# Both similarity products ahead of the position entries, both gates first on ScalarE, fewer TensorE fillers

## The chip, the cores and the metric

The kernel runs as one launch on the eight cores of one Trainium2 chip. Each core works on one batch element, with a full copy of the weights; the cores exchange nothing. The metric is the device time of one execution, in microseconds, of the slowest core. A profiled execution gives for each core a span, from its first to its last instruction, and a time of its own that also holds what lies around the span.

## The reference, cut to what matters

The model layer has three stages: a slot attention over a long context (three rounds with a GRU), a self-attention over 64 tokens with 16 heads, and a feed-forward stage with 8 experts. The change touches the self-attention alone. Each head's similarities `sim` are used twice: as scores, and, through a sigmoid and a running sum, as positions at which a small table of position entries is read.

```python
def _cope(q, sim, pos_emb):
    G = jax.nn.sigmoid(sim)
    P = jnp.flip(jnp.cumsum(jnp.flip(G, axis=-1), axis=-1), axis=-1)
    P = jnp.minimum(P, T_MAX - 1)
    P_floor = jnp.floor(P)
    P_ceil_i = jnp.ceil(P).astype(jnp.int32)
    P_floor_i = P_floor.astype(jnp.int32)
    E = jnp.einsum('bnc,ct->bnt', q, pos_emb)
    E_ceil = jnp.take_along_axis(E, P_ceil_i, axis=-1)
    E_floor = jnp.take_along_axis(E, P_floor_i, axis=-1)
    w = P - P_floor
    return w * E_ceil + (1.0 - w) * E_floor
...
q, k, v = (to_heads(q), to_heads(k), to_heads(v))
sim = jnp.einsum('bid,bjd->bij', q, k) * scale
sim = sim + _cope(q, sim, pos_emb)
attn = jax.nn.softmax(sim, axis=-1)
out = jnp.einsum('bij,bjd->bid', attn, v)
out = out.reshape(B, h, N, d).transpose(0, 2, 1, 3).reshape(B, N, h * d)
return out @ Wout + b_out
```

## The kernel before, in words

The code is written engine by engine. Each engine runs its own list in the written order, and semaphores tie the lists together: `wait_ge` holds an engine, `then_inc` releases the others. No scheduler moves anything.

In the self-attention the 16 heads are laid out as 8 blocks `t` of two heads. A block's two heads lie on partitions 0 to 63 and 64 to 127. Blocks 0 to 3 are group 0, blocks 4 to 7 group 1, and nearly every step exists once for each group.

- TensorE makes the queries and keys (`project`, whose matmuls have line L656). ScalarE copies the queries out (L572), VectorE the keys (L1333).
- `sims(g)` (L894) then makes, for one group, 8 products for `SIM[g]` (bank 4 or 5) and 8 for `EP[g]` (bank 6 or 7), `EP` being the position entries `E` of the reference. Each is a product of a 64 by 64 corner of the array: the head on the lower partitions uses the lower rows and columns, the other head the upper ones. The loop puts a `SIM` product of one corner beside an `EP` product of the other corner, so that the two that run side by side write different banks. One semaphore, `sim_full`, says that both are made.
- ScalarE turns `SIM[g]` into gates by a tanh (`half_gates`, L577) and copies `EP[g]` into two tables (`both_tables`, L580 and L581). The gates of group 1 are scaled on ScalarE (L587), those of group 0 on VectorE (L1388).
- VectorE makes the positions: running sums (L1367), floors (L1375), a second scan (L1379), shifts (L1383), bit masks (L1359, L1364). It then reads the table in five rounds of `copy_predicated` (`shift_pick`, L1417), for both groups in each round, while ScalarE copies the table between rounds (`move`, L594). The semaphore `picked` counts these. After that come differences (L1430) and the four `neighbours` products (L1436, L1438).
- TensorE meanwhile makes the values (L907), runs fillers, and makes `REST` (L918, L919), which waits for a cast on ScalarE (`even_cast`, L602) and is read by `neighbours`. A filler is a matmul of a zero tile of 512 columns (`idle`, L663) whose result nobody reads. After more fillers it adds the picked entries and the neighbours into the scores: six products at L925 in the order `add_entry(0)`, `add_entry(1)`, `add_neighbours(0)` (two), `add_neighbours(1)` (two).
- The softmax starts on VectorE with `largest(0)` (L1443), which waits for the fourth of these six products, and `largest(1)`, which waits for the sixth. Exponentials on ScalarE (L608), the turning of the weights (L953), the products with the values (L964) and the output projection (L972) follow, and then the feed-forward stage (L1000 and after), which streams its expert weights by DMA.

Of the kernel before, what the change touches and what calls it, by code (L numbers as in the profile page):

```python
# [39 lines left out]
def perceiver_program(nc, d, shapes):  # L40

    N, D, M, H, DH, E, F = shapes
# [13 lines left out]
    with ExitStack() as ctx:  # L56
        def sb(name, shape, dt=F32):
            return ctx.enter_context(nc.sbuf_tensor(name, shape, dt))

        def sem(name):  # L60
            return ctx.enter_context(nc.semaphore(name))
# [92 lines left out]
        kT = sb("kT", [P, KC, N])  # L154
        pos_tab = sb("pos_tab", [P, N])
# [20 lines left out]
        def over(words, dt=F32):  # L176
            nonlocal base
            part = arena2[:, base:base + words]
            base += words
            return part if dt == F32 else part.bitcast(dt)  # L180
# [4 lines left out]
        qT = over(KN).rearrange("p (t n) -> p t n", t=KC)  # L185
# [35 lines left out]
        in_aqk, in_av, in_wo, in_pos, in_bo, in_gw = (  # L221
            sem(n) for n in ("in_aqk", "in_av", "in_wo", "in_pos", "in_bo", "in_gw"))
# [8 lines left out]
            a_done U_full upd_done uT_full u_hi u_lo  # L231
            r_full n_full z_full r_tanh z_tanh n_sum n_tanh
            h_turned x1b_done x_split_hi x_split_lo xT32_done q_proj k_proj v_proj q_taken k_taken v_taken
            sim_full gate_tanh gate_made pads_made tab_made moved picked up_done down_part cope_added
            logit_done p_exp p_done aT_full aT_done
            o_full y_full x3T_done logits_full e2_in e2_out
            even_cast rest_made up_full th_done sg_done hid_done hT_full hT_done down_done y_done mask_made step""".split()
# [6 lines left out]
         weighed, a_done, U_full, upd_done, uT_full, u_hi, u_lo,  # L244
         r_full, n_full, z_full, r_tanh, z_tanh, n_sum, n_tanh,
         h_turned, x1b_done, x_split_hi, x_split_lo, xT32_done, q_proj, k_proj, v_proj, q_taken, k_taken,
         v_taken, sim_full, gate_tanh, gate_made, pads_made, tab_made, moved, picked, up_done, down_part, cope_added,
         logit_done, p_exp, p_done, aT_full,
         aT_done, o_full, y_full, x3T_done, logits_full, e2_in, e2_out,
         even_cast, rest_made, up_full, th_done, sg_done, hid_done, hT_full, hT_done, down_done, y_done, mask_made, step) = (S[n] for n in names)  # L250
# [15 lines left out]
        HT4 = KC // 2  # L266
# [3 lines left out]
        SIM = [bank[:, 4 + g, 0:HN].rearrange("p (t n) -> p t n", n=N) for g in range(2)]  # L270
        EP = [bank[:, 6 + g, 0:HN].rearrange("p (t n) -> p t n", n=N) for g in range(2)]
# [160 lines left out]
        def _(act):  # L432
# [142 lines left out]
            def half_gates(g):  # L575
                act.wait_ge(sim_full, g + 1)
                act.activation(gate[:, hv[g]], SIM[g], ACT.Tanh, scale=0.5).then_inc(gate_tanh, 1)  # L577

            def both_tables(g):
                act.activation(tab[:, 0, hv[g], 0:N], EP[g], ACT.Copy)  # L580
                act.activation(tab[:, 1, hv[g], 0:N], EP[g], ACT.Copy).then_inc(tab_made, 1)  # L581

            half_gates(0)
            both_tables(0)
            half_gates(1)
            act.wait_ge(gate_tanh, 2)
            act.activation(gate[:, hv[1]], gate[:, hv[1]], ACT.Copy, bias=-0.5, scale=0.5).then_inc(gate_made, 1)  # L587
            both_tables(1)

            def move(g, i):  # L590
# [60 lines left out]
        def _(pe):  # L651
# [8 lines left out]
            def idle(b, n):  # L660

                for _ in range(n):
                    pe.matmul(bank[:, b, :], idle16[:, 0:P], idle16[:], start=True, stop=True)  # L663
# [215 lines left out]
            def project(w, out, g, done):  # L879
                for i, t in enumerate(range(g * HT4, (g + 1) * HT4)):  # L880
                    last = split(out[g][:, i * N:(i + 1) * N], lambda a, c: aqk16[:, w, a, c, t * P:(t + 1) * P],
                                 lambda b, c: xT16[:, b, c * N:(c + 1) * N], i == 0, i == HT4 - 1)
                last.then_inc(done, 1)

            def sims(g):

                pe.wait_ge(q_taken, g + 1)
                pe.wait_ge(k_taken, g + 1)
                for r0 in range(2):
                    for i in range(HT4):  # L890
                        t = g * HT4 + i
                        for out, r, mov in ((SIM[g], r0, kT[:, t]), (EP[g], 1 - r0, pos_tab[:])):
                            rows = slice(r * DH, (r + 1) * DH)
                            last = pe.matmul(out[rows, i], qT[rows, t], mov[rows], start=(i == 0), stop=(i == HT4 - 1))  # L894
                last.then_inc(sim_full, 1)

            for g in range(2):
                project(0, QP, g, q_proj)
                project(1, KP, g, k_proj)
            pe.wait_ge(in_pos, 16)  # L900
            sims(0)
            pe.wait_ge(xT32_done, 1)
            pe.wait_ge(in_av, 16)

            def values(c):
                for r in range(2):
                    last = pe.matmul(VP[r * N:(r + 1) * N], xT32[:, c * N:(c + 1) * N], av[:, c, r], start=(c == 0),  # L907
                                     stop=(c == C - 1))
                return last

            sims(1)
            values(0)
            values(C - 1).then_inc(v_proj, 1)

            idle(3, 22)

            pe.wait_ge(even_cast, 1)
            pe.matmul(REST, ident, pos, start=True, stop=False)  # L918
            pe.matmul(REST, ident, fr, start=False, stop=True).then_inc(rest_made, 1)  # L919
            idle(3, 2)  # L920
            pe.wait_ge(picked, 8)
            idle(3, 3)

            def into_scores(g, part, last=False):
                return pe.matmul(SIM[g].rearrange("p t n -> p (t n)"), ident, part, start=False, stop=last,  # L925
# [99 lines left out]
            for c in range(C):  # L1025
                for h in range(C):
                    last = pe.matmul(bank[h * N:(h + 1) * N, 6, 128:128 + E], x3T[:, c * N:(c + 1) * N], gw[:, c],
                                     start=(c == 0), stop=(c == C - 1))
# [548 lines left out]
```

## Time and profile before

| what | value |
| --- | --- |
| median of 3 runs | 131.14 us (122.14 to 131.32) |
| time of the profiled execution | 121.85 us |
| its span, slowest core (core 4) | 119.5 us |
| spans of the eight cores | 118.5 to 119.5 us |
| TensorE matmul busy | 107.7 us (90%), 1316 instructions |
| VectorE busy | 71.2 us (60%), 248 instructions |
| ScalarE busy | 55.4 us (46%), 173 instructions |
| GpSimd busy | 28.0 us (23%), 36 instructions |

The span is that of one execution; 121.85 us is its time on the clock by which the runs are timed. TensorE's share counts the fillers: 103 of its matmul records are fillers, with 27.7 us between them. One matmul of 32-bit data stands in the trace as two records, so that the 16 products of `sims(0)` are 32 records. A product's duration in a row holds its way through the array, so neighbours overlap; the pace is read from the starts.

### The profile page before, as it was taken

The page shows a single profiled execution, that of the slowest core. Times are in us where ns is not written, and L with a number is a line of the kernel's source. Part 1 is how long each engine was busy: PE and PEld are TensorE (multiplying, and loading weights), DVE is VectorE, ACT ScalarE, POOL GpSimd, SP SyncE. Part 2 cuts the span into 40 slices and gives each one's busy share as a digit, 9 for nine tenths or more (in the row PEclk, how much of TensorE's full clock was granted, in tenths as well). Part 3 has the DMA queues.
Part 4 walks back from the last instruction along what each step waited for, and adds up shares of the span by engine and source line. Part 5 has one row for each costly group of instructions (what it writes and reads, how often), then busy time and mean ns, then how long its engine had stood idle before and what let it go on. Part 6 is the DMA issues. An engine that isn't in the chain of part 4 may idle for free.

```text
span 119.5 us, 3272 instructions; the slowest of 8 cores (118.5 to 119.5 us)
## 1 busy us (share of the span) xinstructions
PE 107.7 (90%) x1316; PEld 69.3 (58%) x1316; DVE 71.2 (60%) x248; ACT 55.4 (46%) x173; POOL 28.0 (23%) x36
## 2 busy tenths in 40 slices
PE   5978989988896998969989998999899999999992
PEld 2556857667496854957634953456373335555581
DVE  5289597895559646595473369995533673323210
ACT  4017999991379933699500271722410123131320
POOL 4052087996030291304901000000001000000000
PEclk9999999999999999999999999999999999999999
DMA  3999999997000000000029999999999995000000
GB/s 60 227 289 258 347 374 335 313 304 312 8 5 0 5 0 0 5 0 5 0 58 396 336 271 307 339 333 299 347 322 354 335 339 195 1 0 5 3 0 22
DMA packets 4925, 21.24 MB, mean 178 GB/s; under 512 B 941, under 2 KB 1455, under 8 KB 3503
## 3 DMA queue, kind: packets, MB, share of 16 engines
q1 hardware_dynamic: 4623, 20.77, 53.6%
q10 hardware_dynamic: 288, 0.27, 0.7%
q8 instruction: 10, 0.16, 0.6%
q14 instruction: 4, 0.03, 0.1%
HBM read 20.97 MB, written 0.07 MB: 176 GB/s over the span
## 4 chain that ended last, share of the span: by engine, by line
PE 40%; issue 27%; DVE 19%; ACT 7%; POOL 5%; POOLq 1%; DVEq 0%
PE bank L1000 12%; PE bank L656 6%; PE bank L1019 6%; PE bank L663 6%; PE bank L813 4%; ACT aqk L445 2%; PE bank L1009 2%; POOL arena L392 2%; DVE e L1149 2%; DVE mx L1155 1%; DVE e L1202 1%; ACT e L495 1%; POOL A L385 1%; DVE arena L1279 1%; PE bank L747 1%
## 5 line engine op out<-in xcount | busy, mean ns | idle before, releaser
L663 PE MATMUL bank<-idle 128*128 128x512 f16 x103 | 27.7, 402 | 2.1 <-DVE idle L1082 1.2
L663 PEld LDWEIGHTS bank<-idle 128*128 128x128 f16 x103 | 10.1, 106 | 13.7 <-issue 4.9
L813 PE MATMUL bank<-arena,e 128*64 128x129 f32 x156 | 9.9, 276 | 2.2 <-DVE e L1202 2.2
L495 ACT ACTIVATE e<-e,shift,rinv 128x64 f32<-128x64 f32 x27 | 11.5, 429 | 0.4 <-DVE shift L1162 0.4
L360 POOL TENSOR_TENSOR aqk<-aqk 128x1024 f16<-128x1024 f32 x4 | 8.4, 2132 | 11.6 <-ACT aqk L487 5.9
L813 PEld LDWEIGHTS bank<-arena,e 128*64 128x64 f32 x156 | 8.5, 135 | 3.5 <-DVE e L1202 3.2
L353 POOL TENSOR_TENSOR ln_r<-ln_var,minus_half 128x1 f32<-128x1 f32 x3 | 1.7, 566 | 35.0 <-DVE ln_var L1063 35.0
L640 ACT ACTIVATE arena<-bank 128x256 f32<-128x256 f32 x8 | 3.1, 384 | 12.7 <-PE bank L1000 12.7
L1491 DVE SCALAR_TENSOR_TENSOR arena<-arena,bank 128x256 f32<-128x256 f32 x8 | 3.4, 420 | 9.0 <-ACT arena L640 9.0
L656 PE MATMUL bank<-q,arena 128*128 128x64 f16 x234 | 8.0, 193 | 0.7 <-DVE arena L1279 0.6
L656 PEld LDWEIGHTS bank<-q,arena 128*128 128x128 f16 x234 | 7.4, 98 | 1.8 <-DVE arena L1279 1.2
L656 PE MATMUL bank<-h,arena 128*128 128x64 f16 x144 | 6.4, 193 | 1.2 <-DVE h L1269 0.9
L1000 PE MATMUL bank<-gu_early,arena 128*64 128x512 f32 x32 | 7.3, 597 | 0.0
L656 PEld LDWEIGHTS bank<-h,arena 128*128 128x128 f16 x144 | 5.5, 98 | 2.6 <-DVE h L1269 1.9
L704 PE MATMUL bank<-arena 128*128 128x512 f32 (+1 forms) x16 | 5.6, 491 | 0.0
L495 ACT ACTIVATION_READ_ACCUMULATOR e<-e,shift,rinv 128x1 f32 x27 | 5.1, 189 | 0.0
L1019 PEld LDWEIGHTS bank<-dn_early,arena 128*64 128x64 f32 x64 | 3.8, 137 | 2.3 <-issue 2.3
L1279 DVE TENSOR_TENSOR arena<-bank,arena 128x512 f16<-128x512 f32 (+1 forms) x7 | 4.4, 646 | 1.2 <-ACT arena L440 1.2
L1508 DVE SCALAR_TENSOR_TENSOR arena<-arena,bank 128x256 f32<-128x256 f32 x8 | 3.8, 481 | 1.6 <-PE bank L1009 1.4
L1202 DVE TENSOR_TENSOR e<-e,rw 128x256 f32<-128x256 f32 (+2 forms) x12 | 4.5, 375 | 0.4
L633 ACT ACTIVATE arena<-bank 128x512 f32<-128x512 f32 (+1 forms) x5 | 2.6, 512 | 4.2 <-PE bank L1009 4.2
L445 ACT ACTIVATE aqk<-arena 128x256 f16<-128x256 f32 x11 | 4.4, 409 | 0.0
(203 smaller groups left out, 214.4 us busy)
## 6 DMA issues: line engine op xcount, KB each, us to landing
gu_early<-in_gu SPq DMA_DIRECT2D x4, 1024.0 KB, 11.6
aqk<-in_aqk SPq DMA_DIRECT2D x1, 2048.0 KB, 19.5
dn_early<-in_dn SPq DMA_DIRECT2D x4, 512.0 KB, 13.6
aqk<-in_gu SPq DMA_DIRECT2D x2, 1024.0 KB, 24.0
arena<-in_gu SPq DMA_DIRECT2D x2, 1024.0 KB, 26.1
arena<-in_ctx_main SPq DMA_DIRECT2D x3, 516.0 KB, 7.8
av<-in_av SPq DMA_DIRECT2D x1, 1024.0 KB, 21.4
wo<-in_wo SPq DMA_DIRECT2D x1, 1024.0 KB, 20.2
```

Source lines behind the costliest of these rows:

```text
L360: pool.tensor_tensor(aqk16[:, w, 1, c], aqk32[:, w, c], aqk16[:, w, 0, c], ALU.subtract).then_inc(aw_lo, 1)
L445: ins = act.activation(junk[:, t].rearrange("p (c n) -> p c n", c=C), X[:, t, :, 0:P], ACT.Square, accum_out=ms[:, t:t + 1])
L495: ins = act.activation(e32[:, t], e32[:, t], ACT.Exp, scale=rinv[:, t:t + 1], bias=shift[:, t:t + 1], accum_out=sm[:, t:t + 1])
L656: ins = pe.matmul(out, stat(a, c), mov(b, c), start=(first and i == 0), stop=(last and i == len(todo) - 1))
L663: pe.matmul(bank[:, b, :], idle16[:, 0:P], idle16[:], start=True, stop=True)
L704: last = pe.matmul(FOLD[e][part], wv[:, o, e * P:(e + 1) * P], wihT[:, o, g0:g1], start=(o == 0), stop=(o == C - 1))
L813: last = pe.matmul(U[c * N:(c + 1) * N], e32[:, t], X[:, t, c], start=(t == 0), stop=(t == MT - 1))
L1000: last = pe.matmul(UP[e % UPS][h * N:(h + 1) * N], x3T[:, c * N:(c + 1) * N], gu_of(e)[:, c, h].rearrange("p g n -> p (g n)"), start=(c == 0),
L1019: last = pe.matmul(OUT[c * N:(c + 1) * N], hidT[:, e % 4, j, h * N:(h + 1) * N], dn_of(e)[:, f, c], start=(e == 0 and f == 0), stop=(e == ...
L1202: dve.tensor_tensor(e32[:, t0:t1], e32[:, t0:t1], bc(rw[:, t0:t1]), ALU.mult).then_inc(a_done, 1)
L1279: dve.tensor_tensor(XT16[:, 1, :, t0 * P:t1 * P], XTP[g], XT16[:, 0, :, t0 * P:t1 * P], ALU.subtract).then_inc(XT_lo, 1)
L1508: dve.scalar_tensor_tensor(hid[:, k], sg[:, k], share[:, e:e + 1], UP[e % UPS][:, FH:2 * FH], ALU.mult, ALU.mult).then_inc(hid_done, 1)
```

## The change

`sims(g)` now makes the 8 products of `SIM[g]` alone, and a new `entries(g)` the 8 of `EP[g]`. Both use a new helper, `head_products`, whose loop takes a block's lower head and then its upper head, so that the two corners that run side by side write the same bank, on different partitions. The order on TensorE is `sims(0)`, `sims(1)`, `entries(0)`, `entries(1)`. `sim_full` now speaks of the similarities alone; a new semaphore `ep_full` speaks of the entries, and `both_tables` waits for it. ScalarE makes both gates and scales those of group 1 ahead of all four table copies. The 22 fillers before `REST` become 19. The wait for `picked` to reach 8, between two and three fillers behind `REST`, is gone together with the three fillers behind it.

```diff
@@ ScalarE
             def both_tables(g):
+                act.wait_ge(ep_full, g + 1)
                 act.activation(tab[:, 0, hv[g], 0:N], EP[g], ACT.Copy)
                 act.activation(tab[:, 1, hv[g], 0:N], EP[g], ACT.Copy).then_inc(tab_made, 1)
 
             half_gates(0)
-            both_tables(0)
             half_gates(1)
             act.wait_ge(gate_tanh, 2)
             act.activation(gate[:, hv[1]], gate[:, hv[1]], ACT.Copy, bias=-0.5, scale=0.5).then_inc(gate_made, 1)
+            both_tables(0)
             both_tables(1)
@@ TensorE
+            def head_products(g, out, mov_of):
+
+                for i in range(HT4):
+                    t = g * HT4 + i
+                    for r in range(2):
+                        rows = slice(r * DH, (r + 1) * DH)
+                        last = pe.matmul(out[rows, i], qT[rows, t], mov_of(t)[rows], start=(i == 0),
+                                         stop=(i == HT4 - 1))
+                return last
+
             def sims(g):
-
                 pe.wait_ge(q_taken, g + 1)
                 pe.wait_ge(k_taken, g + 1)
-                for r0 in range(2):
-                    for i in range(HT4):
-                        t = g * HT4 + i
-                        for out, r, mov in ((SIM[g], r0, kT[:, t]), (EP[g], 1 - r0, pos_tab[:])):
-                            rows = slice(r * DH, (r + 1) * DH)
-                            last = pe.matmul(out[rows, i], qT[rows, t], mov[rows], start=(i == 0), stop=(i == HT4 - 1))
-                last.then_inc(sim_full, 1)
+                head_products(g, SIM[g], lambda t: kT[:, t]).then_inc(sim_full, 1)
+
+            def entries(g):
+                pe.wait_ge(in_pos, 16)
+                head_products(g, EP[g], lambda t: pos_tab[:]).then_inc(ep_full, 1)
 
-            pe.wait_ge(in_pos, 16)
             sims(0)
+            sims(1)
+            entries(0)
             pe.wait_ge(xT32_done, 1)
             pe.wait_ge(in_av, 16)
...
-            sims(1)
+            entries(1)
             values(0)
             values(C - 1).then_inc(v_proj, 1)
 
-            idle(3, 22)
+            idle(3, 19)
 
             pe.wait_ge(even_cast, 1)
             pe.matmul(REST, ident, pos, start=True, stop=False)
             pe.matmul(REST, ident, fr, start=False, stop=True).then_inc(rest_made, 1)
             idle(3, 2)
-            pe.wait_ge(picked, 8)
-            idle(3, 3)
```

The built lists show it. This is TensorE's list of the kernel before, from the last pair of `sims(1)` to the softmax (`bank<-idle` is a filler; `arena` holds the queries and most tiles of this stage):

```order
L894 MATMUL bank<-kT,arena 64x64
L894 MATMUL bank<-pos_tab,arena 64x64
L907 MATMUL bank<-av,arena 64x512 x4
L663 MATMUL bank<-idle 128x512 x22
L918 MATMUL bank<-arena,const 128x512
L919 MATMUL bank<-arena,const 128x512
L663 MATMUL bank<-idle 128x512 x5
L925 MATMUL bank<-arena,const 128x256 x6
```

And the same place in the changed kernel, from the projections on:

```order
L657 MATMUL bank<-arena,aqk 128x64 x96
L892 MATMUL bank<-kT,arena 64x64 x16
L892 MATMUL bank<-pos_tab,arena 64x64 x16
L916 MATMUL bank<-av,arena 64x512 x4
L664 MATMUL bank<-idle 128x512 x19
L927 MATMUL bank<-arena,const 128x512
L928 MATMUL bank<-arena,const 128x512
L664 MATMUL bank<-idle 128x512 x2
L932 MATMUL bank<-arena,const 128x256 x6
```

All 16 similarity products now stand in one row ahead of the 16 entry products, and six fillers fewer stand between the values and the six products into the scores.

ScalarE's list, from the copies of the queries to the copy of the values, before:

```order
L572 ACTIVATE arena<-bank 128x256 x2
L577 ACTIVATE arena<-bank 128x256
L580 ACTIVATE arena<-bank 128x4x64
L581 ACTIVATE arena<-bank 128x4x64
L577 ACTIVATE arena<-bank 128x256
L587 ACTIVATE arena<-arena 128x256
L580 ACTIVATE arena<-bank 128x4x64
L581 ACTIVATE arena<-bank 128x4x64
L597 ACTIVATE arena<-bank 128x512
```

And now:

```order
L572 ACTIVATE arena<-bank 128x256 x2
L577 ACTIVATE arena<-bank 128x256 x2
L587 ACTIVATE arena<-arena 128x256
L581 ACTIVATE arena<-bank 128x4x64
L582 ACTIVATE arena<-bank 128x4x64
L581 ACTIVATE arena<-bank 128x4x64
L582 ACTIVATE arena<-bank 128x4x64
L598 ACTIVATE arena<-bank 128x512
```

The first pair of table copies has moved behind the gates of group 1 and their scaling.

## Rows read from the trace of the kernel before

**Rows 1.** Spans and mean granted TensorE clock of two cores.

```profile
core 4: 119.5 us, clock 1.000
core 7: 119.4 us, clock 1.000
```

**Rows 2.** The page: 40 slices of the span (clock, DMA share), one costly group.

```profile
PEclk9999999999999999999999999999999999999999
DMA  3999999997000000000029999999999995000000
L1000 PE MATMUL bank<-gu_early,arena 128*64 128x512 f32 x32 | 7.3, 597 | 0.0
```

**Rows 3.** Timeline, TensorE, core 4: start, duration (us), instruction, [idle before].

```profile
68.01 0.27 PE L894 MATMUL bank<-kT,arena 64*64 64x64 f32 x1
...
68.47 0.22 PE L894 MATMUL bank<-kT,arena 64*64 64x64 f32 x1
...
68.94 0.27 PE L894 MATMUL bank<-kT,arena 64*64 64x64 f32 x2
...
70.03 1.94 PE L907 MATMUL bank<-av,arena 128*64 128x512 f32 x8
71.89 1.47 PE L663 MATMUL bank<-idle 128*128 128x512 f16 x6
73.87 3.61 PE L663 MATMUL bank<-idle 128*128 128x512 f16 x16 [0.51 <-issue]
77.32 1.02 PE L918 MATMUL bank<-arena,const 128*128 128x512 f32 x2
...
79.03 1.24 PE L663 MATMUL bank<-idle 128*128 128x512 f16 x5
80.11 2.75 PE L925 MATMUL bank<-arena,const 128*128 128x256 f32 x12
```

**Rows 4.** Timeline, ScalarE, core 4.

```profile
69.22 0.38 ACT L577 ACTIVATE arena<-bank 128x256 f32<-128x256 f32 x1 [1.41 <-PE bank L894]
...
70.56 0.42 ACT L587 ACTIVATE arena<-arena 128x256 f32<-128x256 f32 x1
...
75.52 0.61 ACT L602 ACTIVATE arena<-arena 128x512 f32<-128x512 int16 x1
```

**Rows 5.** Timeline, VectorE, core 4.

```profile
68.12 0.42 DVE L1333 TENSOR_SCALAR kT<-bank 128x256 f32<-128x256 f32 x1 [0.91 <-PE bank L656]
69.73 0.29 DVE L1388 TENSOR_SCALAR arena<-arena 128x256 f32<-128x256 f32 x1 [1.19 <-ACT arena L577]
...
71.20 0.68 DVE L1367 TENSOR_TENSOR_SCAN arena<-restart,arena 128x256 f32<-128x256 f32 x1
...
78.41 0.78 DVE L1417 COPY_PREDICATED arena<-arena 128x252 f32<-128x252 int16 x2 [0.20 <-ACT arena L594]
...
79.75 0.42 DVE L1436 SCALAR_TENSOR_TENSOR arena<-bank,arena 128x256 f32<-128x256 f32 x1
...
82.11 0.42 DVE L1443 TENSOR_REDUCE arena<-bank 128x4 f32<-128x256 f32 x1 [0.95 <-PE bank L925]
```

**Rows 6.** Timeline, TensorE, core 7.

```profile
72.43 4.92 PE L663 MATMUL bank<-idle 128*128 128x512 f16 x22
...
79.98 2.77 PE L925 MATMUL bank<-arena,const 128*128 128x256 f32 x12
```

**Rows 7.** Timeline, VectorE, core 7.

```profile
70.27 0.29 DVE L1388 TENSOR_SCALAR arena<-arena 128x256 f32<-128x256 f32 x1 [1.19 <-ACT arena L577]
...
80.29 0.42 DVE L1436 SCALAR_TENSOR_TENSOR arena<-bank,arena 128x256 f32<-128x256 f32 x1
...
82.00 0.42 DVE L1443 TENSOR_REDUCE arena<-bank 128x4 f32<-128x256 f32 x1 [0.30 <-PE bank L925]
```

**Rows 8.** Groups of instructions by shape, TensorE, core 4, 86 to 89 us.

```profile
L964 PE MATMUL bank<-arena 64*64 64x64 f32 x32 | 0.9, 230 | 0.1
```

**Rows 9.** Timeline, TensorE, core 2.

```profile
73.76 3.61 PE L663 MATMUL bank<-idle 128*128 128x512 f16 x16 [0.75 <-issue]
```

More of the change, by code:

```diff
@@ L233, in perceiver_program @@
             h_turned x1b_done x_split_hi x_split_lo xT32_done q_proj k_proj v_proj q_taken k_taken v_taken
-            sim_full gate_tanh gate_made pads_made tab_made moved picked up_done down_part cope_added
+            sim_full ep_full gate_tanh gate_made pads_made tab_made moved picked up_done down_part cope_added
             logit_done p_exp p_done aT_full aT_done
@@ L246, in perceiver_program @@
          h_turned, x1b_done, x_split_hi, x_split_lo, xT32_done, q_proj, k_proj, v_proj, q_taken, k_taken,
-         v_taken, sim_full, gate_tanh, gate_made, pads_made, tab_made, moved, picked, up_done, down_part, cope_added,
+         v_taken, sim_full, ep_full, gate_tanh, gate_made, pads_made, tab_made, moved, picked, up_done, down_part, cope_added,
          logit_done, p_exp, p_done, aT_full,
```

## The prediction

> **What bounds the kernel now.** I read the spans of the cores first. They end within 1 us of each other at the full clock; the last two are core 4 at 119.5 us and core 7 at 119.4 us [rows 1], so both have to get faster. The page comes next: the granted clock is at its top level (2.4 GHz, written 9) in all 40 slices, and the DMA share falls to nothing in slice 35, at about 34 x 119.5 / 40 = 101.6 us [rows 2]. The chain of waits is not usable here: it has one piece of 27 us without an owner across this whole stage. So the stage is read from the timelines of TensorE, ScalarE and VectorE between 68 and 83 us.
>
> Two paths start with the similarity products, from 68.01 us on [rows 3], and meet again. **VectorE's path** starts when ScalarE has made the gates of group 0, at 69.22 us [rows 4]. From its first step at 69.73 VectorE works almost without a stop (one wait of 0.20 us) until `neighbours` at 79.75 [rows 5]. **TensorE's path** is values, 22 fillers, `REST`, five fillers, and then the six products into the scores, which begin at 80.11 [rows 3]. The softmax then starts at 82.11, and VectorE stands still for 0.95 us before it, with TensorE as the releaser [rows 5]. So on core 4 TensorE is late: the entries for its first product were picked by about 78.41 + 0.45 = 78.86 us, the first merge of the last round [rows 5], and it began 1.25 us later.
>
> Core 7 is another case. Its 22 fillers run through [rows 6], while core 4 stops for 0.51 us after the sixth, with no releaser [rows 3]. Its products begin at 79.98, its softmax at 82.00, and VectorE waits 0.30 us [rows 7]. There the two paths are nearly level, and that core decides how much of TensorE's gain can be used.
>
> **The terms, TensorE.** A filler costs (77.32 - 73.87) / 16 = 0.216 us [rows 3]. Six go: -1.30 us. The wait for `picked` to reach 8 goes too; I cost it at nothing, since the five fillers around it run as one piece of 1.24 us [rows 3].
>
> The 16 products of one group take 68.94 - 68.01 = 0.93 us and a last step, or 0.47 us for each eight, the point at which the eighth pair of records stands (68.47) [rows 3]. Split into four times eight they cost the same total. New is that `sims(1)` follows `sims(0)` directly, and needs the keys of group 1: these are ready at 68.12 + 0.42 = 68.54 [rows 5], plus 0.05 for the signal, against a TensorE that is ready at about 68.53. That is a restart: the first record of a run costs 0.11 us instead of 0.06 (my reading of the starts there), so I add 0.11 us in all. TensorE's path gains 1.30 - 0.11 = 1.19 us.
>
> **The terms, VectorE.** `sim_full` for group 0 now follows 8 products instead of 16. The last record that it waits for starts at 68.47 instead of 68.94: 0.47 us earlier [rows 3]. The gates and VectorE's whole list move by that. Who could hold it on the way? The gates of group 1, which come second on ScalarE now: `sims(1)` ends near 69.3, tanh and scaling (0.38 and 0.42 [rows 4]) end near 70.2, and the second running sum, at 71.20 before [rows 5], wants them at 70.73. The four table copies end 0.3 us earlier than before, near 71.3, and are wanted after 74. `even_cast` (L602, 75.52 to 76.13 [rows 4]) waits for a mask of VectorE and moves with it; `REST` wants it near 76.7. `REST` itself ends at 79.03 - 0.65 + 0.11 = 78.5 and is wanted by `neighbours` at 79.28. ScalarE's copy of the values comes 0.11 us later, with 2 us of idle time behind it. SP and GpSimd have nothing in the change. All of that is hidden with 0.4 us or more to spare.
>
> **How the paths meet.** The softmax starts 2.00 us after the first of the six products (82.11 - 80.11): four products of 0.43 us and 0.28 us until VectorE has it. The third product needs the first of `neighbours`, which is ready for TensorE at its start + 0.42 + 0.06.
>
> - Core 4: the products start at 80.11 - 1.19 = 78.92, so TensorE is ready for the third at 79.78. VectorE allows it at 79.75 + 0.48 - 0.47 = 79.76. Softmax at 79.78 + 0.86 + 0.28 = 80.92 instead of 82.11: **-1.19 us**, span 118.3 us.
> - Core 7: products from 79.98 - 1.19 = 78.79 [rows 6], third possible at 79.65. VectorE allows it at 80.29 + 0.48 - 0.47 = 80.30 [rows 7]. TensorE waits 0.65 us. Softmax at 80.30 + 1.14 = 81.44 instead of 82.00: **-0.56 us**, span 118.8 us.
>
> Behind the softmax all waits are on this chain, and the feed-forward stage is one run on TensorE: its line L1000 has no idle time before it [rows 2]. Could it run into its weights? The transfers are over at 101.6 us, and the chain of waits has the last expert's first matmuls (the last piece of L1000) at 110.8; 1 us less leaves over 8 us. So the gain is kept. The slowest core becomes core 7 with 118.8 us, 0.7 us under 119.5. What lies around the span is 121.85 - 119.5 = 2.35 us. **Sum: 118.8 + 2.35 = 121.2 us**, against 121.85. That is the scale of the profiled execution; it is near the lowest of the three runs shown (122.14) and 9.3 us under their median, and the forecast is for executions of the profiled kind.
>
> **The unknown price.** In the kernel before, the two corners that work side by side write different banks: `SIM` and `EP` alternate [rows 3], and the only other products of this shape, L964, also alternate banks between the row halves [rows 8]. Now upper and lower corner write the same bank, on other partitions. No row here shows that. Nearest for "no cost" is L1000, where two column halves (full rows) write one bank: 592 to 597 ns per record [rows 2], and 32 records in 7.3 us of busy time, 0.23 us each, about half of what 512 columns cost alone (0.43 us between the records of L918, from 77.32 to 79.03 [rows 3]). So sharing a bank does not by itself stop the overlap. The middle bound is that the corners take turns: the 32 products, two groups of 0.93 us, then cost twice as much, +1.87 us on TensorE. The upper bound is that every one of the 64 records waits for the one before it to end: 64 x 0.22 - 1.87 = +12.2 us. A gain is excluded, since the pace is already that of two corners at once. I take 0, because L1000 is nearest in what it shares.
>
> The Trainium skill speaks against this: "TensorEngine Tiling (Array Packing)", section "Restrictions and Gotchas", says that different row tiles write to different PSUM banks and cannot access the same bank at the same time. No run here shows that yet; by that rule the time would be that of the second rival, 122.4 us.
>
> **Rivals.**
> 1. *TensorE's whole gain arrives* (120.7 us). If in the new execution the late cores are those with the stop among the fillers, like core 4, the slowest span is 118.3. For it: core 2 has such a stop too, of 0.75 us [rows 9], and VectorE is the later path only where there is none. Against it: core 7 is as late as core 4 without a stop.
> 2. *The corners take turns in one bank* (122.4 us, slower). Then the gates of group 0 come no earlier (8 products in 0.94 us). Core 7: products from 79.98 - 1.19 + 1.87 = 80.66, the third at 81.52 (VectorE allows 80.77), softmax at 82.66, +0.66 us: span 120.1. Core 4 loses its stop and gets +0.17. From 1.19 us of extra time in these 32 products on, the kernel is slower than before. For it: no row shows one bank written from both row halves. Against it: L1000.
> 3. *The gates come earlier and something else takes it* (121.8 us): ScalarE reacts later, or a stop of TensorE moves or grows, as these differ between cores by more than 0.5 us [rows 3, 6, 9]. Then only noise is left.
> 4. *More than 2%, slower*: between the bounds above for one bank, or a lower clock with fewer fillers. Against the clock: TensorE is still busy in nearly all of 69 to 83 us, with 0.65 us of new waiting at most.
>
> **How the numbers follow.** Forecast 0.58, own range 120.9 to 121.6. Rival 1: 0.15. Rival 2: 0.10. Rival 3: 0.12. Rival 4: 0.03. Over 2% faster: 0.02, which would need 2.4 us. The range 120.4 to 122.6 takes in the forecast and rivals 1 to 3 with 0.3 us of scatter between executions (122.14 against 121.85), and leaves out the ends of each and rival 4, under 2 in 10. 2% is 2.4 us, about what a measurement of this kernel can tell from no change: faster 0.03, within 0.92, slower 0.05.
>
> **What would show it.** The second half of `sims` should keep the pace of 0.06 us a product; 0.12 means rival 2. ScalarE's first gate should start 0.74 us behind the start of the first product, not 1.21 us as before (69.22 - 68.01). VectorE from the first step to `neighbours` should keep its 10.02 us. The wait of the first `largest` for TensorE should still stand there, and TensorE should now wait for VectorE before the third of the six products on cores without a stop. The forecast is wrong if the pace halves, if the stop among the fillers grows beyond 1 us, or if the feed-forward stage, from its first matmul to the end, is longer than before.

## The result, and the profile after

The changed kernel is slightly faster. Over 20 runs each its median is 121.75 us and that of the kernel before 122.9 us; the ratio of the two is 0.9922, with a 95% interval of 0.9897 to 0.9947, so about 0.95 us. That is less than 2%. In some executions the cores of one die, or a single core, are granted a lower clock and take 4 to 9 us more; all ratios here leave those executions out, and where a mean span is given it is over the cores at full clock alone, with its standard error.

The profiled execution of the changed kernel took 122.82 us, one of the longer ones, and its spans say why it should be read core by core:

```profile
core 2: 119.1 us, clock 1.000
...
core 7: 120.4 us, clock 1.000
```

Here is TensorE on core 2, whose row marks no stop among its fillers (timeline: start, duration, instruction, [idle before]), from the values to the last product into the scores:

```profile
70.91 1.94 PE L916 MATMUL bank<-av,arena 128*64 128x512 f32 x8
72.78 4.48 PE L664 MATMUL bank<-idle 128*128 128x512 f16 x19
...
79.25 1.03 PE L932 MATMUL bank<-arena,const 128*128 128x256 f32 x4
80.42 2.00 PE L932 MATMUL bank<-arena,const 128*128 128x256 f32 x8 [0.15 <-DVE arena L1443]
```

The six products are split now: two, then a wait for VectorE's `neighbours` (L1443), then four. In [rows 3, 6] they were one piece. ScalarE and VectorE on the same core:

```profile
69.42 0.38 ACT L577 ACTIVATE arena<-bank 128x256 f32<-128x256 f32 x1 [0.94 <-PE bank L892]
70.09 0.38 ACT L577 ACTIVATE arena<-bank 128x256 f32<-128x256 f32 x1 [0.28 <-PE bank L892]
```

```profile
69.94 0.29 DVE L1395 TENSOR_SCALAR arena<-arena 128x256 f32<-128x256 f32 x1 [0.71 <-ACT arena L577]
79.95 0.42 DVE L1443 SCALAR_TENSOR_TENSOR arena<-bank,arena 128x256 f32<-128x256 f32 x1
...
81.66 0.42 DVE L1450 TENSOR_REDUCE arena<-bank 128x4 f32<-128x256 f32 x1 [0.30 <-PE bank L932]
```

From the first to the last step of VectorE's path it is 10.01 us (79.95 - 69.94), as in [rows 5, 7]. TensorE's similarities on this core:

```profile
68.69 1.36 PE L892 MATMUL bank<-kT,arena 64*64 64x64 f32 x32
```

The first gate follows the first product by 0.73 us (69.42 - 68.69); it was 1.21 us in [rows 3, 4].

For comparing kernels whose cores start this stage at different moments, one distance does the work: **from the first similarity product to the softmax's first step** (`largest(0)`, L1443 before, L1450 after). The stage behind it did not change: from there to VectorE's last step, the addition into the output, it is 35.12 or 35.13 us in both kernels (cores 0 and 1 of each). The distance, in us, core by core:

```
core                  0      1      2      3      4      5      6      7
before            13.88  13.45  14.35  13.45  14.10  13.44  13.46  13.45
after             12.98  12.97  12.97  12.98  13.16  13.52  12.97  14.14
```

So a core without a stop gains 0.48 us. The row's number for a stop counts from the end of the sixth filler. Counted from that filler's start to the next one's, less the usual 0.22 us, a stop is 0.16 us longer. So counted, the stops of the kernel before are 0.45, 0.91 and 0.66 us (cores 0, 2 and 4), and all of it shows in the distance (0.43, 0.90 and 0.65 us): TensorE had no slack. In the changed kernel the first 0.6 us cost nothing: cores 3 and 6 (0.61 and 0.40 us) lose at most 0.01 us, and cores 4, 5 and 7 lose 0.19, 0.55 and 1.17 us of 0.81, 1.17 and 1.79. Core 7 has by far the longest stop:

```profile
72.99 1.47 PE L664 MATMUL bank<-idle 128*128 128x512 f16 x6
76.08 2.97 PE L664 MATMUL bank<-idle 128*128 128x512 f16 x13 [1.63 <-issue]
```

It even delays `REST`, and with it `neighbours`; that core, not VectorE's path, made the slowest span of this execution.

### The profile page after: what moved, and what is told of

It is laid out like the page before. It is cut to its first block, busy times and chain, and to the rows that moved or that the text cites. A ratio compares the mean times of both kernels' runs of the same rounds, so it can differ in the third digit from the quotient of the medians.

```text
span 120.4 us, 3260 instructions; the slowest of 8 cores (118.2 to 120.4 us)
## 1 busy us (share of the span) xinstructions
PE 107.6 (89%) x1310; PEld 69.5 (58%) x1310; DVE 71.7 (59%) x248; ACT 55.4 (46%) x173; POOL 28.3 (24%) x36
## 4 chain that ended last, share of the span: by engine, by line
PE 41%; issue 28%; DVE 19%; POOL 6%; ACT 4%; POOLq 1%; DVEq 0%
PE bank L1007 12%; PE bank L657 6%; PE bank L1026 6%; PE bank L664 6%; PE bank L814 4%; ACT aqk L445 2%; PE bank L1016 2%; POOL arena L392 2%; DVE e L1156 2%; DVE mx L1162 1%; DVE e L1209 1%; POOL A L385 1%; POOL rinv L370 1%; DVE arena L1286 1%; PE bank L748 1%
## 5 line engine op out<-in xcount | busy, mean ns | idle before, releaser
L664 PE MATMUL bank<-idle 128*128 128x512 f16 x97 | 26.6, 407 | 3.3 <-issue 1.6
L664 PEld LDWEIGHTS bank<-idle 128*128 128x128 f16 x97 | 9.6, 108 | 14.3 <-issue 6.2
L467 ACT ACTIVATE hsq<-h 128x128 f32<-128x128 f32 x3 | 0.9, 310 | 8.3 <-DVE h L1124 6.5
```

## The experiments

The theory: there are two paths, TensorE's list and VectorE's list, and the later one sets the softmax. The change shortens both; either half alone meets the other path. The rivals are that the fillers alone, or the earlier gates alone, make the gain. A second question came from the profile after: what the stop among the fillers is, and what it costs.

### The fillers alone

The kernel before, with this edit:

```diff
-            idle(3, 22)
+            idle(3, 19)
...
             idle(3, 2)
-            pe.wait_ge(picked, 8)
-            idle(3, 3)
```

> The kernel before with the shorter TensorE list alone (19 fillers for 22, the wait for picked and three fillers behind REST gone), similarities and entries interleaved as before. Theory of two paths: TensorE reaches the six products 1.30 us earlier, VectorE's path stays, so that on a core without a stop among the fillers the softmax comes only about 0.1 us earlier, on a core with a stop 0.7 us or more; slowest core about 0.2 to 0.4 us faster than before (ratio 0.997 to 0.999), and TensorE waits over 0.6 us before the third product on cores without a stop. Rival, fillers alone make the gain: ratio 0.992 as in the changed kernel.

Measured: ratio 0.9969 (0.9944 to 0.9994). The distance to the softmax is 13.45 or 13.46 us on all eight cores, the value of the cores without a stop before: not 0.1 us better. TensorE on core 7 shows where most of the 1.3 us went:

```profile
79.04 1.13 PE L923 MATMUL bank<-arena,const 128*128 128x256 f32 x4 [0.32 <-DVE arena L1415]
80.35 2.00 PE L923 MATMUL bank<-arena,const 128*128 128x256 f32 x8 [0.18 <-DVE arena L1434]
```

It waits before the first product for the picked entries and again before the third. It also waits before `REST`, which begins at 76.31, just behind the end of `even_cast` (75.64 + 0.61 = 76.25). The wait before the third product is therefore shorter than the 0.6 us expected. Without the earlier VectorE, fewer fillers buy nothing where there is no stop. No row of this profiled execution marks one, so the small gain of the runs most likely comes from executions that do have stops; no profile here shows one of them.

### The order alone

The changed kernel, with the long TensorE list put back:

```diff
-            idle(3, 19)
+            idle(3, 22)
...
             idle(3, 2)
+            pe.wait_ge(picked, 8)
+            idle(3, 3)
```

> The changed kernel with the long TensorE list put back (22 fillers, the wait for picked and three fillers behind REST): the new order of products, gates and tables alone. Theory of two paths: VectorE's path starts 0.47 us earlier after the first product, but the softmax waits for TensorE, which is 0.1 to 0.2 us later than before; slowest core 0.1 to 0.2 us slower (ratio 1.001 to 1.002), VectorE idle before the first largest grows to 0.9 us on cores without a stop. Rival, the earlier gates make the gain: ratio 0.995.

Measured: ratio 1.0001 (0.9978 to 1.0024), and a mean span of 119.53 +- 0.06 us against 119.40 +- 0.04. The distance is 13.64 or 13.65 us on six cores, 0.20 us more than before; core 1 has a stop (14.37 us), and core 6 had a mean clock of 0.986 (13.85 us). VectorE stands idle ahead of the softmax:

```profile
82.00 0.42 DVE L1452 TENSOR_REDUCE arena<-bank 128x4 f32<-128x256 f32 x1 [0.98 <-PE bank L934]
```

That is 0.98 us on core 4, where a core without a stop had 0.30 us in [rows 7]. The earlier gates arrive at an engine that waits longer for TensorE. The two halves give 0.3% and 0.0%, together 0.8%: both rivals fall, and the theory of two paths holds.

### The stop: a place in the list, or a time

The changed kernel with three fillers fewer ahead of this stage, in a wait for the second normalisation:

```diff
             ln_means(1)
-            idle(0, 7)
+            idle(0, 4)
             ln_turn(1)
```

> The changed kernel with four for seven fillers between the means and the turn of the second normalisation, in slack. Theory of the code fetch: TensorE's stop belongs to a place in its instruction list where a new block of code has to be there, so it moves from behind the 6th to behind about the 9th filler after the values, 0.65 us later, and gets shorter by that; fewer cores have it. Rival, the stop belongs to a time or to the tile that the filler writes: it stays behind the 6th. Time: ratio to before 0.988 to 0.992.

Measured: no ratio is on record for this run; the mean span is 118.63 +- 0.06 us, 0.77 +- 0.07 less than before (119.40 +- 0.04) on that chip, which is what the changed kernel gains. In the profile one core of eight has the stop:

```profile
72.53 2.12 PE L664 MATMUL bank<-idle 128*128 128x512 f16 x9
74.92 2.32 PE L664 MATMUL bank<-idle 128*128 128x512 f16 x10 [0.28 <-issue]
```

It stands behind the ninth filler, not the sixth, and TensorE passes the sixth without a stop on all eight cores. In every other run of either kernel that has a stop here, it stands behind the sixth. So it belongs to a place in the instruction list, three fillers further on because three were taken away before it; that it moved is seen on one core.

What is fetched there is, most likely, a 16 KB packet of queue q8, kind instruction; the page has ten of them. The trace does not say for which engine a packet is, so times have to tie it to TensorE. Set beside TensorE (core by core; the packet's landing is its start and duration from the transfer records):

```
kernel, core          packet lands   TensorE goes on after the stop
before, 0                    72.22   73.62
before, 4                    72.37   73.87
before, 2                    72.47   73.76
after, 6                     72.88   74.20
after, 4                     73.19   74.47
after, 3                     73.25   74.58
after, 5                     73.58   75.11
after, 7                     74.51   76.08
```

TensorE goes on 1.3 to 1.6 us behind the landing, wherever that falls. On the cores without a marked stop it had landed 1.2 to 2.5 us before the seventh filler began. On two of them, cores 1 and 2 of the changed kernel (1.3 and 1.2 us), that filler begins 0.42 us behind the sixth and not 0.22 us: a stop too short for the row to mark, which makes core 2's row of 19 fillers 4.48 us long. The stage runs under full transfer load: on core 2 of the kernel before, in the 2 us in which the packet moves, the queues read (packets, MB, share of 16 engines)

```profile
q1 hardware_dynamic: 111, 0.59, 103.6%
q8 instruction: 1, 0.02, 2.9%
```

q1 being the expert weights.

### The stop taken away

The changed kernel, with the loads of experts 1 to 7 held on SyncE:

```diff
                     sp.wait_ge(h_ready, ITERS + 1)
+                elif e == 1:
+
+                    sp.wait_ge(ep_full, 1)
```

> The changed kernel in which the loads of experts 1 to 7 wait on SyncE for the first group of position entries (about 69.5 us) instead of being queued at 60.7 us behind expert 0. Theory: the stop is the wait for a 16 KB code packet that stands behind the expert weights; with the queues empty from about 66 us it lands earlier, before 70 us, and no core stops among the fillers; the softmax is then VectorE's alone on all cores, slowest core 0.3 to 0.8 us faster than the changed kernel (ratio to before 0.985 to 0.990). The transfers end near 106 us, still ahead of the last expert. Rivals: the packet does not depend on the weights (stop stays, same ratio 0.992), or the last experts arrive late (TensorE waits for weights in the feed-forward stage, slower).

Measured: no stop on any core. The packet lands between 68.33 and 69.66 us instead of 71.71 and 74.51, and the distance is 12.97 or 12.98 us on all eight cores. Core 0 shows it, with 4.27 us for the 19 fillers:

```profile
73.02 4.27 PE L667 MATMUL bank<-idle 128*128 128x512 f16 x19
...
80.67 2.00 PE L935 MATMUL bank<-arena,const 128*128 128x256 f32 x8 [0.18 <-DVE arena L1446]
```

When the packet lands depends on the transfer of the weights: the first rival falls. Whether it stands behind them in one order or only shares the engines with them is not shown. The transfers end between 105.3 and 108.2 us, and no stop of TensorE came with that. The time moved less than expected: ratio 0.9917 (0.9893 to 0.9941), mean span 118.71 +- 0.05 us, 0.69 +- 0.06 less than before on that chip, while the changed kernel without this edit is 0.86 +- 0.10 and 0.73 +- 0.09 us under before in the two later groups, on other chips. My expectation was wrong here: on average the stops cost the changed kernel next to nothing, though core 7 of its profile lost 1.17 us to one.

The same edit on the kernel before (there with `sim_full`) asks what the stops cost it:

> The kernel before with the loads of experts 1 to 7 held on SyncE until the first similarities (about 69 us). Theory: part of the change's gain is that the shorter TensorE list absorbs the stop at the code packet; so taking the stop away from the kernel before gains that part alone: no stop on any core, the softmax 13.45 us after the first similarity product everywhere, mean span of the full-clock cores 0.2 to 0.4 us under before (119.4 to 119.5), ratio 0.996 to 0.999. Rival, the stop costs nothing: ratio 1.000.

Measured: the distance is 13.44 to 13.46 us on all cores, the mean span 118.97 +- 0.06 us against 119.28 +- 0.07 for the kernel before on the same chip, 0.31 +- 0.09 us less. Its ratio, 0.9915 (0.9869 to 0.9961), is a larger gain than expected, but only five runs of before, one of them 123.79 us, carry it; the mean span is the better measure. Beside it on that chip ran the changed kernel again:

> The changed kernel once more, on the same chip as the three beside it: ratio to before 0.990 to 0.994, softmax 12.97 us after the first similarity product on cores without a stop.

It has 118.55 +- 0.05 us, 0.73 +- 0.09 less than before. Its ratio, 0.987 (0.9826 to 0.9914), is again a larger gain than expected, from the same few runs of before. So some 0.3 us of the gain is the stops that the shorter TensorE list absorbs, and 0.42 +- 0.08 us is left for the two paths together on cores without a stop, where the profiles show 0.48.

### More fillers taken away

These ran as one group with the changed kernel beside them. No ratio is on record for the group, so mean spans are compared.

> The changed kernel as it is, on the same chip as the three beside it. Both theories: ratio to before 0.990 to 0.994.

The changed kernel has 118.65 +- 0.06 us there, before 119.51 +- 0.08.

```diff
-            idle(3, 19)
+            idle(3, 16)
```

> The changed kernel with 16 fillers for 19 ahead of REST. Theory of two paths: on cores without a stop VectorE already sets the softmax, which keeps coming 12.97 us after the first similarity product; TensorE only waits 0.65 us longer. Cores with a stop gain up to 0.65 us, so the slowest core gains 0 to 0.3 us on the changed kernel (ratio to before 0.988 to 0.992). Rival, each filler taken away is time won: 0.65 us, ratio to before 0.987 or less.

Measured: 118.69 +- 0.06 us, no different. Cores 4 to 7 of its profile (clock 1.000) have 12.97 or 12.98 us, and TensorE now waits before the first product as well as before the third (core 4):

```profile
78.94 1.13 PE L932 MATMUL bank<-arena,const 128*128 128x256 f32 x4 [0.32 <-DVE arena L1424]
80.25 2.00 PE L932 MATMUL bank<-arena,const 128*128 128x256 f32 x8 [0.18 <-DVE arena L1443]
```

Another 0.65 us off TensorE's list bought nothing: VectorE sets the softmax.

> 16 fillers and the loads of experts 1 to 7 held on SyncE until the first group of entries. Theory: no stop on any core, VectorE sets the softmax at 12.97 us after the first product everywhere, and the time is that of the held kernel with 19 fillers: ratio to before 0.990 to 0.993. Rival, TensorE still sets it: ratio 0.985 to 0.988.

Measured: 118.74 +- 0.11 us, the same again. The distance that was expected is not shown by this run; the rival of 0.985 to 0.988 has no support in the spans.

### One bank, two corners

The helper with its loops exchanged:

```diff
-                for i in range(HT4):
-                    t = g * HT4 + i
-                    for r in range(2):
+                for r in range(2):
+                    for i in range(HT4):
+                        t = g * HT4 + i
                         rows = slice(r * DH, (r + 1) * DH)
```

> The changed kernel with the helper's two loops exchanged: four products of the lower corner, then four of the upper one, so that the corners take turns. It prices what side-by-side work in one bank is worth. Theory that the corners do work side by side in one bank: without it a product takes about 0.107 us instead of 0.058, the 32 products 1.5 to 1.9 us more, the first gates come 0.4 us later and the values 1.4 us later; slowest core 0.3 to 0.8 us slower than the changed kernel (ratio to before 0.995 to 1.000). Rival, weights loaded ahead hide it and the order inside a group does not matter: pace and time as in the changed kernel.

Measured: 119.04 +- 0.08 us, 0.39 +- 0.10 more than the changed kernel beside it. The first gate comes 1.00 us behind the first product instead of 0.73, and from the first product to the values it takes 2.69 us instead of 2.22. The distance to the softmax is 13.24 or 13.25 us on the cores at clock 1.000, 0.27 us more, as the first gate is later. So the order inside a group does matter, and the two corners do gain from standing side by side in one bank; but the whole section got longer by 0.47 us, not by 1.5 to 1.9. Within a run of one corner a product takes 0.117 us, near the 0.107 us expected. What I had not expected is that a run of one corner overlaps the next run of the other, so that the cost is paid at the edges. It goes so far that products that stand 4 apart in the list, of different operations, alternate in the trace (core 4; two records make one product):

```profile
69.08 0.22 PE L892 MATMUL bank<-kT,arena 64*64 64x64 f32 x1
69.13 0.22 PE L892 MATMUL bank<-pos_tab,arena 64*64 64x64 f32 x1
69.14 0.22 PE L892 MATMUL bank<-kT,arena 64*64 64x64 f32 x1
```

### VectorE's path made shorter

If VectorE sets the softmax, a step off its list must show in full. The gates are `0.5 * tanh(s / 2) - 0.5`, which is minus the sigmoid of `-s`. With `Sigmoid` neither engine has to scale them, and the running sum subtracts instead of adding.

```diff
+            act.wait_ge(tables_made, 5)
+            act.activation(warm[:, 0:1], minus_half[:, 0:1], ACT.Sigmoid)
             act.wait_ge(ln_turned, 2)
...
-                act.activation(gate[:, hv[g]], SIM[g], ACT.Tanh, scale=0.5).then_inc(gate_tanh, 1)
+                act.activation(gate[:, hv[g]], SIM[g], ACT.Sigmoid, scale=-1.0).then_inc(gate_tanh, 1)
...
-            act.wait_ge(gate_tanh, 2)
-            act.activation(gate[:, hv[1]], gate[:, hv[1]], ACT.Copy, bias=-0.5, scale=0.5).then_inc(gate_made, 1)
...
+            act.activation(warm[:, 1:2], minus_half[:, 0:1], ACT.Exp)
             act.wait_ge(logit_done, 1)
...
-                                              ALU.max, ALU.add)
+                                              ALU.max, ALU.subtract)
...
-            half(0, lambda g: dve.tensor_scalar(gate[:, hv[g]], gate[:, hv[g]], 0.5, -0.5, ALU.mult, ALU.add))
```

> The changed kernel with the gates made by one Sigmoid of the negated similarities, its table loaded by a dummy ahead of the stage and Exp's by another behind the last table copy: VectorE's first step (L1395, 0.33 us until the next) and ScalarE's scaling of group 1 are gone. Theory: VectorE sets the softmax where there is no stop, so it comes 12.65 us after the first similarity product instead of 12.97, and the slowest core gains 0.2 to 0.33 us on the changed kernel (ratio to before 0.988 to 0.991). Rival: TensorE or a table load takes it (no gain, or slower by a load on ScalarE before the gates).

> The same with 16 fillers for 19, so that TensorE is as far ahead of VectorE as in the changed kernel and further: 12.65 us on all cores, stops up to 0.9 us absorbed; ratio to before 0.986 to 0.990. Rival: the same time as with 19 fillers.

Measured: the distance is 12.63 to 12.65 us with 19 fillers (12.82 on core 0, which has a stop of 0.31 us) and 12.64 us on all eight cores with 16. Both table loads lie in idle time of ScalarE (core 7, timeline):

```profile
60.31 1.28 ACT L570 ACT_TABLE_LOAD   x1
...
78.48 1.28 ACT L608 ACT_TABLE_LOAD   x1
```

Mean spans: 118.21 +- 0.07 and 118.27 +- 0.05 us, against 118.55 +- 0.05 for the changed kernel on the same chip: 0.34 +- 0.09 and 0.28 +- 0.07 us less, as one step of VectorE is worth. The three fillers fewer add nothing to that, as the rival of the second run had it. Ratios to before are 0.9857 (0.9782 to 0.9932) and 0.9854 (0.9799 to 0.9908). Their intervals are wide; the mean spans and the distances say that this version beats both kernels, by about 0.3% over the changed one.

## Why the prediction came out as it did

The forecast was 121.2 us, 0.65 us under the profiled execution; the measured gain is about 0.95 us in the slowest core and 0.73 to 0.86 us in the mean span. As an absolute time the measured 121.75 us lies in the range of 120.4 to 122.6 us, but not in the forecast's own 120.9 to 121.6, and it is nearest to the 121.8 of rival 3, by which something takes the gain away. What parts the two is the base: the sum starts from 121.85 us, and none of the 20 runs of the kernel before was under 122.14. So the time alone could not have told forecast from rival 3; the rows below do. Point by point:

- **Two paths that meet.** Shown, by the two halves of the change (0.9969 and 1.0001 against 0.9922) and by the wait for VectorE before the third product.
- **VectorE's path, -0.47 us.** This held. The first gate comes 0.48 us earlier (0.73 against 1.21), the list behind it keeps its 10.01 or 10.02 us.
- **TensorE's path, -1.30 + 0.11.** The second term was too small. From the first product to the values it takes 2.22 us instead of 2.02, so 0.20 us. On core 2 the key copy of group 1 starts at 68.80, 0.11 us behind the first product as before, and takes 0.42 us; `sims(1)` starts at 69.37, 0.15 us behind its end, where I had allowed 0.05 us for the signal.
- **How the paths meet, core 7.** The step said -0.56 us; it is -0.48. Behind a product that has waited for VectorE the softmax comes some 0.1 us later: 1.24 us after the third product on core 2, where the prediction had 1.14 from [rows 3, 5], in which nothing waits. The rows show the same step at the first two products, 1.13 us where they have waited (core 7 of the fillers alone) against 1.03 us where they have not (core 2 above); why is open. That is why the fillers alone gave nothing where the sum gives them 0.1 us. TensorE's wait before the third product was put at 0.65 us and came out smaller, as the first product now begins only when its entries are picked; that costs nothing, since the third product is VectorE's to release.
- **The slowest core is one like core 7, without a stop.** This step fell. In the runs the gain is larger than its 0.65 us. The likely reason is that the changed kernel absorbs most of the stops: taking them away from the kernel before is worth 0.31 us of mean span. In the profiled execution it was core 7 with a stop of 1.63 us, a case named as one that would break the forecast ("grows beyond 1 us"); a rarer thing than this one profile suggests, as the kernel with held weights is no faster. The stop itself had no cause in the prediction; the late packet of code is that cause, as far as the times and the two kernels with held weights show.
- **One bank, two row halves: cost 0.** The pace inside a group stays at 0.058 us a product, in one bank as in two. The rule of the Trainium skill ("TensorEngine Tiling (Array Packing)", "Restrictions and Gotchas") that different row tiles cannot access one bank at the same time does not show as time here, the two corners writing different partitions; the 122.4 us that the prediction gave for that case would have been a ratio above 1. [Rows 2] have 597 ns for a record of L1000, and not 592 to 597; nothing hangs on it.
- **The price of rival 2, +1.87 us,** was mis-sized: with the corners in turns it is 0.47 us on TensorE and 0.27 us on VectorE's path, and the kernel would still have been faster than before (mean spans 119.04 against 119.51 us).
- **All other covers held.** The second gates, the table copies and `even_cast` are in time; the feed-forward stage is as long as before.

## What to carry to other kernels

Where two engines' lists meet in a wait, shortening either alone is worth almost nothing; look for the wait before the join and shorten both. Measure the distance between two fixed instructions core by core, since the span of the slowest core mixes it with accidents. A stop with no releaser, in the middle of a run of identical instructions, is worth setting beside the instruction packets of the transfer queues: here it is code that lands late while bulk weights move. Slack on the engine that stops absorbs such a stop up to its own size, 0.6 us here.

## What the runs showed of the hardware that was not expected

- A 16 KB packet of instructions that moves through busy transfer queues lands 2.1 to 5.5 us later, core by core, than with the next experts held back (71.71 to 74.51 us against 68.33 to 69.66). Where it lands late enough, TensorE stands still until 1.3 to 1.6 us after the landing, for up to 1.63 us. The Trainium skill, in "Runtime: NRT & Kernel Launch", section "Instruction fetch mechanics", has the sequencer fetch 16 KiB pages by a queue of its own and the cost mostly hidden; the size agrees with the trace (ten packets of 16,384 bytes on q8), the cost is not always hidden here, as 8 of the 16 cores of the two profiles stop for 0.24 to 1.63 us.
- Runs of products on different corners of the array overlap across the program's order (0.47 us more for 32 products with the corners in turns, where 0.117 us a product, one after the other, would make 1.9 us more).
